# Grouped-query attention: the value product read from turned fp16 planes, with the lower plane made in one VectorE instruction

## The edit

- The values are kept as two fp16 planes. VectorE takes the largest magnitude of each of the 128 rows of the value projection (`v_scale`), ScalarE scales the row by it when it copies the projection, and the factor is taken out again when the output of the value product is read (`out_hi`, `out_lo`).
- TensorE reads the turned fp16 planes themselves; the copies to fp32r on ScalarE and VectorE are gone. `plane_t` now has two buffers, by unit, and the DMA that turns waits for the value product of two units before.
- GpSimd no longer scales and no longer subtracts. ScalarE makes the upper plane straight from the exponentials with the factor as its scale, and VectorE makes the lower plane in one instruction (multiply, then subtract).
- GpSimd now makes all lower planes of the output weights; two of four were VectorE's.

```diff
@@ -1030,6 +1030,7 @@
     x, xhi, xlo, ident = env["x"], env["xhi"], env["xlo"], env["ident"]
     SCALE = float(D1) ** -0.5
     LIFT = 4096.0
+    VTOP = 8192.0
     NU = B * G1
     with ExitStack() as ctx:
         s = Stage(nc, ctx, name)
@@ -1040,12 +1041,13 @@
         wlo = {k: s.sb(f"{k}wlo", [P, n], F32R) for k, n in parts.items()}
         khi, klo = s.sb("khi", [P, B * T], F32R), s.sb("klo", [P, B * T], F32R)
         vt = s.sb("vt", [P, T])
-        vhi, vlo = s.sb("vhi", [P, NT * D1], F32R), s.sb("vlo", [P, NT * D1], F32R)
+        vhi, vlo = s.sb("vhi", [P, NT * D1], F16), s.sb("vlo", [P, NT * D1], F16)
+        vpeak, vin, vout = s.sb("vpeak", [P, B]), s.sb("vin", [P, B]), s.sb("vout", [P, B])
         qhi = [s.sb(f"qhi{n}", [P, T], F32R) for n in range(2)]
         qlo = [s.sb(f"qlo{n}", [P, T], F32R) for n in range(2)]
         prob = s.sb("prob", [P, TB, T])
-        plane, plane_t = [s.sb(f"plane{n}", [P, 2 * T], F16) for n in range(TB)], [s.sb(f"plane_t{n}", [P, 2 * TB, P], F16) for n in range(TB)]
-        pthi, ptlo = s.sb("pthi", [P, TB, T], F32R), s.sb("ptlo", [P, TB, T], F32R)
+        plane = [s.sb(f"plane{n}", [P, 2 * T], F16) for n in range(TB)]
+        plane_t = [s.sb(f"plane_t{n}", [P, TB, 2 * TB, P], F16) for n in range(2)]
         ohi, olo = s.sb("ohi", [P, NU, T], F32R), s.sb("olo", [P, NU, T], F32R)
         nmax, rsum, rinv = s.sb("nmax", [P, 2 * TB]), s.sb("rsum", [P, 2 * TB]), s.sb("rinv", [P, 2 * TB])
         flat = s.sb("flat", [P, TB])
...
@@ -1098,17 +1100,14 @@
             @block.sync
             def _(sp):
                 def load(k, g):
-                    if k == "o":
-                        wait(sp, odd_owlo_ready, G1 // 2 * (g + 1))
-                    wait(sp, wlo_ready[k], (G1 // 2 if k == "o" else pieces[k]) * (g + 1))
+                    wait(sp, wlo_ready[k], pieces[k] * (g + 1))
                     sp.dma_start(raw[k][:, :], dram["gqa_" + k][g + 1]).then_inc(loaded[k], 16)
 
                 def turn(g, u, t):
                     n = QT * g + 4 * u + t
                     wait(sp, lower_ready, n + 1)
-                    wait(sp, pthi_ready, n - 3)
-                    wait(sp, ptlo_ready, n - 3)
-                    sp.dma_start_transpose(plane_t[t][:, :, :], plane[t][:, :]).then_inc(turned[t], 16)
+                    wait(sp, out_ready, NU * g + u - 1)
+                    sp.dma_start_transpose(plane_t[u % 2][:, t, :, :], plane[t][:, :]).then_inc(turned[t], 16)
 
                 def body(g):
                     for u in range(NU):
@@ -1177,14 +1176,14 @@
 
                 def values(g, u):
                     b = u // G1
-                    wait(pe, pthi_ready, QT * g + 4 * u + 4)
-                    wait(pe, ptlo_ready, QT * g + 4 * u + 4)
+                    for t in range(TB):
+                        wait(pe, turned[t], 16 * (NU * g + u + 1))
                     wait(pe, olo_ready, NU * g + u - 1)
                     if u % G1 == 0:
                         wait(pe, vlo_ready, 2 * g + b + 1)
                     for k in range(TB):
                         last = three_passes(pe, outp[u % 2][:, :], col(vhi, b * TB + k), col(vlo, b * TB + k),
-                                            pthi[:, k, :], ptlo[:, k, :], k == 0, k == TB - 1)
+                                            plane_t[u % 2][:, :, k, :], plane_t[u % 2][:, :, TB + k, :], k == 0, k == TB - 1)
                     last.then_inc(out_ready, 1)
 
                 def out_heads(bank, g, b, t, heads):
@@ -1193,7 +1192,7 @@
                     for head in heads:
                         wait(pe, olo_ready, NU * g + G1 * b + head + 1)
                         if b == 0 and t == 0:
-                            wait(pe, odd_owlo_ready if head % 2 else wlo_ready["o"], G1 // 2 * g + head // 2 + 1)
+                            wait(pe, wlo_ready["o"], G1 * g + head + 1)
                         last = three_passes(pe, bank[:, :], ohi[:, b * G1 + head, tok], olo[:, b * G1 + head, tok], col(whi["o"], head, C),
                                             col(wlo["o"], head, C), head == 0, head == G1 - 1)
                     return last
@@ -1282,51 +1281,48 @@
                     wait(act, k_ready, n)
                     act.activation(col(khi, half, T), sbank[:, :], ACT.Copy).then_inc(khi_ready, 1)
 
-                def v_copy(n):
-                    wait(act, v_ready, n)
-                    act.activation(vt[:, :], sbank[:, :], ACT.Copy, scale=1.0 / LIFT).then_inc(v_copied, 1)
+                def v_copy(n, half):
+                    wait(act, vin_ready, n)
+                    act.activation(vt[:, :], sbank[:, :], ACT.Copy, scale=vin[:, half:half + 1]).then_inc(v_copied, 1)
 
                 def v_hi(n, half):
                     wait(act, vt_ready, n)
-                    act.activation(col(vhi, half, T), sbank[:, :], ACT.Copy).then_inc(vhi_ready, 1)
-
-                def turned_hi(g, u, t):
-                    wait(act, turned[t], 16 * (NU * g + u + 1))
-                    act.activation(pthi[:, :, t * P:(t + 1) * P], plane_t[t][:, 0:TB, :], ACT.Copy).then_inc(pthi_ready, 1)
+                    act.activation(col(vhi, half, T), sbank[:, :], ACT.Copy, scale=1.0 / LIFT).then_inc(vhi_ready, 1)
 
                 def upper(g, u, t):
-                    wait(act, norm_ready, QT * g + 4 * u + t + 1)
+                    slot = u % 2 * TB + t
+                    wait(act, rinv_ready, QT * g + 4 * u + t + 1)
                     wait(act, turned[t], 16 * (NU * g + u))
-                    act.activation(plane[t][:, 0:T], prob[:, t, :], ACT.Copy).then_inc(upper_ready, 1)
+                    act.activation(plane[t][:, 0:T], prob[:, t, :], ACT.Copy, scale=rinv[:, slot:slot + 1]).then_inc(upper_ready, 1)
 
                 def out_hi(g, u):
+                    b = u // G1
                     wait(act, out_ready, NU * g + u + 1)
-                    act.activation(ohi[:, u, :], outp[u % 2][:, :], ACT.Copy).then_inc(ohi_ready, 1)
+                    act.activation(ohi[:, u, :], outp[u % 2][:, :], ACT.Copy, scale=vout[:, b:b + 1]).then_inc(ohi_ready, 1)
 
                 def body(g):
                     for u in range(NU):
                         for t in range(TB):
                             n, slot = 4 * u + t, u % 2 * TB + t
-                            if u >= 1:
-                                turned_hi(g, u - 1, t)
-                            elif not opening(g):
-                                turned_hi(g - 1, NU - 1, t)
                             wait(act, nmax_ready, QT * g + n + 1)
                             wait(act, lower_ready, QT * g + n - 3)
                             act.activation(prob[:, t, :], score[t][:, :], ACT.Exp, bias=nmax[:, slot:slot + 1],
                                            accum_out=rsum[:, slot:slot + 1]).then_inc(exp_ready, 1)
-                            if t >= 2:
-                                upper(g, u, t - 2)
+                            if u == 3 and t == 0:
+                                v_copy(2 * g + 2, 1)
+                            if u == 7 and t == 0 and not final(g):
+                                v_copy(2 * g + 3, 0)
+                            if t >= 1:
+                                upper(g, u, t - 1)
                         if u + 1 < NU:
                             q_hi(g, u + 1)
                         elif not final(g):
                             q_hi(g + 1, 0)
-                        for t in range(TB - 2, TB):
-                            if u == 4:
-                                wait(act, o_ready, 8 * g)
-                                for piece in range(2):
-                                    split_hi("o", g, 2 * (t - TB + 2) + piece)
-                            upper(g, u, t)
+                        upper(g, u, TB - 1)
+                        if u == 4:
+                            wait(act, o_ready, 8 * g)
+                            for piece in range(G1):
+                                split_hi("o", g, piece)
                         if u == 3 and not final(g):
                             split_hi("kv", g + 1)
                         if u == 0 and not opening(g):
@@ -1339,14 +1335,10 @@
                             out_hi(g - 1, NU - 1)
                         if u == 1:
                             k_hi(2 * g + 2, 1)
-                        if u == 2:
-                            v_copy(2 * g + 2)
                         if u == 3:
                             v_hi(2 * g + 2, 1)
                         if u == 5 and not final(g):
                             k_hi(2 * g + 3, 0)
-                        if u == 6 and not final(g):
-                            v_copy(2 * g + 3)
                         if u == 7 and not final(g):
                             v_hi(2 * g + 3, 0)
 
...
@@ -1375,31 +1365,16 @@
                     pool.tensor_tensor(col(wlo[k], piece, w), col(raw[k], piece, w), col(whi[k], piece, w),
```

(93 more changed lines are left out.)

## The program it belongs to

```python
x = x + 0.5 * _L0_ffn_ref(...)                  # stage 0
x = x + _L0_attn_ref(...)                       # stage 1
x = x + 0.5 * _L0_ffn_ref(...)                  # stage 2
x = x + 0.5 * _L1_ffn_ref(...)                  # stage 3, mixture of experts
x = x + _L1_attn_ref(_layernorm(x), wq, wk, wv, wo)   # stage 4, changed here
x = x + 0.5 * _L1_ffn_ref(...)                  # stage 5, mixture of experts

def _L1_attn_ref(x, wq, wk, wv, wo):
    q, k, v = x @ wq.T, x @ wk.T, x @ wv.T      # 32, 8 and 8 heads of 128
    scores = einsum('bhgqd,bhkd->bhgqk', qg, k) * 128 ** -0.5
    attn = softmax(scores, axis=-1)             # 512 x 512 for each batch and head
    out = einsum('bhgqk,bhkd->bhgqd', attn, v)
    return out @ wo.T
```

## The kernel as it stood

| what | before |
|---|---|
| time, median of 3 runs | 1725.19 us (1725.19 to 1725.3) |
| span of the profiled execution | 1732.3 us |
| stage 4 in that span | about 678 to 1532 us |
| TensorE busy, whole span | 1603.9 us (93%) |
| VectorE, ScalarE, GpSimd busy, whole span | 1001.3, 914.6, 990.0 us |
| GpSimd: scaling, lower plane | 256 x 1069 ns, 256 x 1226 ns |
| ScalarE: upper plane, copy of the upper turned plane | 256 x 626 ns, 256 x 624 ns |
| VectorE: copy of the lower turned plane | 256 x 685 ns |

### Profiler output for the unedited kernel

How to read it: one execution, slowest core, us unless ns; L and a number is a source line. 1 busy time by engine, 2 the same in 40 slices (tenths; PEclk the granted TensorE clock), 3 DMA queues, 4 the chain that set the end, 5 groups by cost and what they waited for, 6 DMA issues and landing times. The chain is left out here.

```text
span 1732.3 us, 26681 instructions
## 1 busy us (share of the span) xinstructions
PE 1603.9 (93%) x8364; PEld 1248.4 (72%) x8364; DVE 1001.3 (58%) x2614; ACT 914.6 (53%) x1881; POOL 990.0 (57%) x1156
## 2 busy tenths in 40 slices
PE   6899999998979996889999999999999999979998
PEld 4587565656667874678878787877878788767886
DVE  6651656644583237465665666666675756666235
ACT  2212767661232222677777777777777777731231
POOL 2342646530313632688777788778787787812533
PEclk9899989998989998999999999999999999989999
DMA  2200000001076643445344443534445344454934
GB/s 88 104 1 3 2 1 2 2 2 38 1 271 220 226 151 115 91 104 122 86 110 111 107 115 79 124 94 109 121 100 131 73 104 91 92 184 161 344 126 152
DMA packets 311297, 179.99 MB, mean 104 GB/s; under 512 B 281608, under 2 KB 282968, under 8 KB 308769
## 3 DMA queue, kind: packets, MB, share of 16 engines
q1 hardware_dynamic: 299360, 152.54, 31.4%
q0 software_dynamic: 11840, 26.25, 4.8%
HBM read 111.08 MB, written 22.54 MB: 77 GB/s over the span
## 5 line engine op out<-in xcount | busy, mean ns | idle before, releaser
L1381 POOL TENSOR_TENSOR st_prob<-st_prob,st_rinv 128x512 f32<-128x512 f32 x256 | 273.7, 1069 | 167.4 <-DVE st_rinv L1463 167.4
L1385 POOL TENSOR_TENSOR st_plane<-st_prob,st_plane 128x512 f16<-128x512 f32 x256 | 311.1, 1226 | 0.2
L1470 DVE TENSOR_REDUCE st_nmax<-st_score 128x1 f32<-128x512 f32 x256 | 175.3, 685 | 198.1 <-PE st_score L114 197.6
L1316 ACT ACTIVATE st_prob<-st_score,st_nmax 128x512 f32<-128x512 f32 x256 | 175.3, 685 | 82.2 <-DVE st_nmax L1470 80.3
L1300 ACT ACTIVATE st_plane<-st_prob 128x512 f16<-128x512 f32 x256 | 160.3, 626 | 108.1 <-POOL st_prob L1381 107.9
L1426 DVE CAST st_ptlo<-st_plane_t 128x512 fp32r<-128x512 f16 x256 | 175.2, 685 | 2.4 <-DMA st_plane_t<-st_plane 2.4
L1295 ACT ACTIVATE st_pthi<-st_plane_t 128x512 fp32r<-128x512 f16 x256 | 159.7, 624 | 6.8 <-DMA st_plane_t<-st_plane 6.6
L2143 DVE CUSTOM_DVE_ANT_0 st1b_dump<-st1b_score,st1b_maskrow 128x128 f32<-128x128 f32 (+3 forms) x256 | 112.8, 488 | 82.2 <-PE st1b_score L1796 56.5
L791 POOL DMA_INDIRECT st_xg<-rows,st_source x62 | 62.8, 1013 | 108.3 <-DVE st_source L979 61.3
L1992 ACT ACTIVATE st1b_slabs<-st1b_across 128x512 f32<-128x512 f32 (+1 forms) x192 | 91.1, 531 | 61.0 <-PE st1b_across L1818 45.8
L661 PE MATMUL st_bank<-st_xts,st_raw 128*128 128x128 f32 x992 | 121.0, 275 | 0.7 <-issue 0.7
(11 more groups left out here) (395 smaller groups left out, 4001.4 us busy)
## 6 DMA issues: line engine op xcount, KB each, us to landing
st_raw<-in_moe_w SPq DMA_DIRECT2D x40, 768.0 KB, 17.8
sorted_outs<-st_ln_xn SPq DMA_DIRECT2D x62, 256.0 KB
st_qraw<-in_gqa_q SPq DMA_DIRECT2D x8, 1024.0 KB, 5.2
st_oraw<-in_gqa_o SPq DMA_DIRECT2D x8, 1024.0 KB, 5.2
rows<-st_ln_xn SPq DMA_DIRECT2D x2, 2048.0 KB, 14.7
st_kvraw<-in_gqa_kv SPq DMA_DIRECT2D x8, 512.0 KB, 3.9
st_plane_t<-st_plane SPq DMA_TRANSPOSE x256
st1a_raw<-in_w_attn SPq DMA_DIRECT2D x3, 1024.0 KB, 5.5
```

The source lines that it names most:

```text
L1316: act.activation(prob[:, t, :], score[t][:, :], ACT.Exp, bias=nmax[:, slot:slot + 1], accum_out=rsum[:, slot:slot + 1]).then_inc(exp_ready, 1)
L1381: pool.tensor_tensor(prob[:, t, :], prob[:, t, :], rinv[:, slot:slot + 1].broadcast_to([P, T]), ALU.mult).then_inc(norm_ready, 1)
L1385: pool.tensor_tensor(plane[t][:, T:2 * T], prob[:, t, :], plane[t][:, 0:T], ALU.subtract).then_inc(lower_ready, 1)
L1470: dve.tensor_reduce(nmax[:, slot:slot + 1], score[t][:, :], AX, ALU.max, negate=True).then_inc(nmax_ready, 1)
```

## Forecast, written ahead of the run

The prediction took TensorE to set the pace in stage 4, busy 97.47 of 100 us. From 1725 us it took 8 us for shorter value matmuls and 3 us for the start: 1714 us, range 1707 to 1724.

## Timing with the edit

New time over old: 0.9736, so faster.

The change took the kernel from 1725.3 us (median of 5 runs, 1725.19 to 1726.26) to 1676.63 us (median of 5 runs, 1673.96 to 1687.77): a ratio of 0.9736, 95% interval 0.9709 to 0.9763, 49 us saved. The forecast was 1714 us with a range of 1707 to 1724; the direction was right, the size was not.

What follows compares the result with a forecast made beforehand.

Steps and rivals of the forecast that it cites:

- Step 1: Stage 4: TensorE sets the pace, busy 97.47 of 100 us, so the gain must come from TensorE itself.
- Step 2: Stage 4: GpSimd's 2,200 ns a tile and the copies leave engines with room already (VectorE 63, ScalarE 72, GpSimd 80).
- Step 3: Stage 4's 768 value matmuls: 11 ns less each, put down to the fp32r weight load; 8 us, at most 10.
- Step 4: First units of stage 4: TensorE's 5.7 us of waits for copies that no longer exist; 3 us of it taken.
- The rival: Stage 4: VectorE's longer service delays the turn in 56 of 64 units, adding 28 us, 1742 us; chance of slower 0.11.

## Review

### Why the prediction was wrong

**The cause.** The kernel lost about 37 us of its 829 us in stage 4 to stalls of TensorE. About 27 of them fell behind the first head, mostly in units 4 and 5 of a head (a head is one of the eight key/value heads that the stage walks through, each in units 0 to 7; its period runs from its first score matmul to that of the next head). Two things had to come together there. GpSimd's long subtractions for the weights' lower planes held VectorE and stood ahead of GpSimd's own next work; and VectorE's and ScalarE's copies of the turned planes (fp16 to fp32r) stood in these engines' queues between that and TensorE. The change deleted the copies. With the copies deleted alone, and GpSimd as busy as before (79 of 100 us), the kernel took 1681.15 us against 1676.63 us for the whole change; a head's period was 98.25 us against 98.33 us, and 103.05 us before. With the copies kept and only GpSimd's subtractions for the key/value weights and two output weights cut to 8 columns, the period fell to 99.35 us and the time to 1699.07 us.

The kernel before shows the first stall, in unit 4 of the fourth head. VectorE, then GpSimd, in the same stretch (start us, duration us):

```profile
1054.79 0.69 DVE L1470 TENSOR_REDUCE st_nmax<-st_score 128x1 f32<-128x512 f32 x1 [2.78 <-PE st_score L114]
1055.40 2.66 DVE L1426 CAST st_ptlo<-st_plane_t 128x512 fp32r<-128x512 f16 x1
1057.98 0.68 DVE L1470 TENSOR_REDUCE st_nmax<-st_score 128x1 f32<-128x512 f32 x1
1058.58 0.15 DVE L1458 RECIPROCAL st_flat<-st_rsum 128x1 f32<-128x1 f32 x1
1058.65 0.40 DVE L1426 CAST st_ptlo<-st_plane_t 128x512 fp32r<-128x512 f16 x1
...
1059.64 0.67 DVE L1422 TENSOR_TENSOR st_vlo<-st_sbank,st_vhi 128x512 fp32r<-128x512 f32 x1
```

```profile
1055.38 2.39 POOL L1375 TENSOR_TENSOR st_kvwlo<-st_kvraw,st_kvwhi 128x1024 fp32r<-128x1024 f32 x1
```

The same copy takes 0.40 us alone and 2.66 us beside GpSimd's 2.39 us; of the 256 copies, the 137 with no GpSimd instruction beside them took 399 to 428 ns. Everything behind the copy on VectorE is late, the values' lower plane (L1422) among it, and the program lets TensorE overwrite that PSUM bank with the output projection only when VectorE has read it. VectorE ends at 1060.31 and TensorE goes on at 1060.41, although the trace books the wait as "issue":

```profile
1059.14 0.39 PE L114 MATMUL st_qbank<-all_xhi,st_qwlo 128*128 128x512 f32 x1
1060.41 0.47 PE L112 MATMUL st_sbank<-st_owhi,st_ohi 128*128 128x512 f32 x1 [0.89 <-issue]
...
1074.27 0.40 PE L114 MATMUL st_sbank<-st_owhi,st_olo 128*128 128x512 f32 x1
1076.21 0.47 PE L112 MATMUL st_outp<-st_pthi,st_vhi 128*128 128x512 f32 x1 [1.54 <-ACT st_pthi L1295]
```

With GpSimd's subtraction cut short, the copy at the place of the first stall is near its usual length:

```profile
1044.35 0.46 DVE L1427 CAST st_ptlo<-st_plane_t 128x512 fp32r<-128x512 f16 x1
```

```profile
1044.32 0.21 POOL L1376 TENSOR_TENSOR st_kvwlo<-st_kvraw,st_kvwhi 128x8 fp32r<-128x8 f32 x1
```

The second stall (1074.27 to 1076.21), one unit later, has more than one source. VectorE is held twice beside GpSimd's output-weight subtractions, at the lower copy and at a subtraction of its own for the output weights (L1434), so a maximum (L1470) is late. ScalarE's exponential (L1316) waits for it, and the upper copy of the last tile (L1295) stands behind that exponential in ScalarE's queue. VectorE, then GpSimd, then ScalarE:

```profile
1069.83 1.52 DVE L1426 CAST st_ptlo<-st_plane_t 128x512 fp32r<-128x512 f16 x1
...
1071.34 1.71 DVE L1434 TENSOR_TENSOR st_owlo<-st_oraw,st_owhi 128x512 fp32r<-128x512 f32 x1
...
1073.58 0.68 DVE L1470 TENSOR_REDUCE st_nmax<-st_score 128x1 f32<-128x512 f32 x1
```

```profile
1069.78 2.72 POOL L1375 TENSOR_TENSOR st_owlo<-st_oraw,st_owhi 128x512 fp32r<-128x512 f32 x2
1072.47 1.48 POOL L1381 TENSOR_TENSOR st_prob<-st_prob,st_rinv 128x512 f32<-128x512 f32 x1
```

```profile
1074.28 0.69 ACT L1316 ACTIVATE st_prob<-st_score,st_nmax 128x512 f32<-128x512 f32 x1 [2.38 <-DVE st_nmax L1470]
...
1074.96 0.62 ACT L1300 ACTIVATE st_plane<-st_prob 128x512 f16<-128x512 f32 x1
1075.48 0.62 ACT L1295 ACTIVATE st_pthi<-st_plane_t 128x512 fp32r<-128x512 f16 x1
```

The trace names ScalarE's copy as the releaser. ScalarE's own load was not the cause: with its rounding of the output weights cut to 8 columns, the period stayed at 103.03 us. But GpSimd's queue has a share of its own. The rounding at 1074.96 needs the probabilities that GpSimd scales, and these came at 1073.95, behind the two weight subtractions. From 1074.96 to the end of the upper copy are 1.14 us, and TensorE goes on 0.11 us later. Had VectorE been on time, the rounding could have started at 1073.95 and TensorE gone on at 1075.20; undisturbed, it would have done so at 1074.50. So, as an estimate from these rows, about 0.7 of the 1.7 us would have stayed. With the copies deleted alone, the same exponential was late by nearly as much, and TensorE had no wait listed between 800 and 1400 us:

```profile
945.16 0.69 ACT L1311 ACTIVATE st_prob<-st_score,st_nmax 128x512 f32<-128x512 f32 x1 [1.97 <-DVE st_nmax L1471]
```

So in unit 5 it counted that the value product no longer waits for a copy in ScalarE's queue. Why that queue was late, by VectorE's hold or by GpSimd's own queue, no run separates. In this one head, matmuls behind the stall stood 0.43 us apart for another 3 us, so that its unit 5 took 17.41 us; in the heads around it, it took 16.1.

The Trainium skill, page "GPSIMD Engine Reference", section "1. Specifications", states that GpSimd shares its SBUF interfaces with VectorE, with contention where VectorE's instruction runs in a two-port mode or has two SBUF inputs. The traces agree for the copy (0.40 to 2.67 us), whose mode they don't show, and for VectorE's subtraction of two SBUF operands (0.68 to 1.72 us), while the maxima, which read PSUM, stay between 671 and 694 ns.

**Step 1, that TensorE sets the pace and freeing the other engines gives nothing: the step that failed.** It was read from 97.47 busy us in 100 at full granted clock. Even the 2.53 us that are missing there would be 21 us in 829. And the figure hides more. A matmul is listed as busy for 0.39 us while the next one starts 0.227 us later, so the first 0.16 us of every stall counts as busy: the stall from 1074.27 to 1076.21 is 1.7 us more than the usual distance and is listed as 1.54 us idle. The same stretch had the better figure: 429 matmuls in 100 us are 0.233 us each, against 0.227 us of undisturbed distance, and the period of 103.05 us could have been held against its content. Stalls of about 4 us a head were there to be removed, and were priced at nothing; with those of the first head, 37 us came from them.

**Step 2, that the copies leave engines which already had room: wrong for VectorE.** 63% busy is an average. What counted was one copy, 419 ns by its median and 2667 ns at its longest, in front of work that TensorE was about to need. Engines with room on average were late in units 4 and 5 of heads 2 to 7.

**Step 3, fp16 matmuls 11 ns shorter, 8 us: right.** The distance went from 0.227 to 0.216 us. Over the matmuls of a unit's value product and those next to it 0.10 us was saved, 6 us in all. That the weight load (188 ns before, 98 after) is the reason, as the prediction put it, fits, but no run tested it apart from the fp16 type. The Trainium skill, page "TensorE: Matmul & The Clock Gate", section "Wait — 56ns, not 53.3ns?", has 215.7 ns for 512 columns; the trace agrees, with 216 ns.

**Step 4, the start, 3 us: mis-sized.** The first head went from 98.38 to 87.54 us, 10.8 us. Only TensorE's listed waits on the upper copy were summed (5.7 us, of which 3 were taken); its wait on the lower copy (1.6 us) was not, nor the slow stretch behind the longest wait, in which the granted clock of a 9 us window was 0.76 and matmuls stood 0.42 us apart.

**The rival, a later turn behind VectorE's longer service, did not come.** The value product's weight loads waited 2.6 us in all for the turning DMA, in 10 places of 0.3 us or less, although VectorE rose from 63 to 71 us of 100.

**What the other half of the change did.** Moving GpSimd's work alone, with the copies kept, took the kernel to 1705.59 us (ratio 0.988): it also freed VectorE, by taking away most of GpSimd's load (the longest lower copy fell from 2667 to 1190 ns). With the copies gone there is little left to free: the period is the same with and without that half (98.33 and 98.25 us), and only the first head gained, 91.22 to 87.54 us. In that head TensorE waited 3.1 us for the turning DMA when the copies alone were deleted, and not at all after the whole change. Going the other way, idle work that filled GpSimd again brought the changed kernel to 1793.67 us, partly because its weight planes came late and partly because VectorE's lower plane, which reads two SBUF operands, rose from 743 to 1154 ns by its median; the two parts were not measured apart.

What stays open: the traces don't separate which of the other stalls (unit 0, and the first head with about 10 of the 37 us) began at the copy and which at the longer chain through GpSimd, and the same holds for unit 5, as said above. About 4 us of the 49 us lie outside the stage and are not explained.

### What to carry to other kernels

On a pipelined engine, hold the number of instructions in a stretch, times their undisturbed distance, against the stretch's length, before calling the engine full: a period that is 4% too long looked like 97% busy here. Look at the longest duration of an instruction and not only its mean: a copy of 0.4 us that sometimes took 2.7 us had a neighbour that held it, and the wait was then booked on the engine that came last in the chain. Two changes that cure the same stall don't add up (18.6 and 43 us alone, 49 together): each has to be measured alone.

### What the runs showed of the hardware

A copy of 128x512 fp16 to fp32r that walks its four key blocks innermost took 695 to 814 ns with no GpSimd instruction beside it, in place of 399 to 428 ns, and was stretched beside GpSimd all the same (median 1021, longest 1773 ns); a slower walk was no protection. GpSimd is held in turn: its subtraction of 128x512 for the output weights took 1287 to 1485 ns before, and 1670 to 1749 ns in the run with the slower walk. A stream of matmuls that goes from fp16 back to fp32r pays little or nothing for it: the two distances across the step took 0.45 us, as between fp32r matmuls, in 32 of the 46 undisturbed units after the change, and 0.47 to 0.51 us in the others.
